# The last stage of a four-layer graph network: value, negative part and exponential summed by identity products on TensorE

## The chip, the cores and the metric

The kernel runs on one core of a Trainium2 chip. The metric is device time in microseconds (us); before the change it is 5312.65 us, the median of three runs (5309.31 to 5315.47). A profile is of one execution, 5313.6 us, whose span from the first to the last profiled instruction is 5311.8 us.

## The reference

Four graph layers follow one another on 50,000 nodes with 64 channels and 50,000 edges sorted by destination. Before each layer the node table is normalised over its channels and cut off at zero, and each layer's result is added to the table `x`. Only the end of the last layer bears on this case:

```python
agg = agg * (deg_in ** (-0.5))[:, None]   # sums over a node's edges
h = agg @ W + b
mean = jnp.mean(h, axis=0)                # over all nodes, for each channel
var = jnp.var(h, axis=0)
h = (h - mean) * jax.lax.rsqrt(var + BN_EPS) * gamma + beta
h = jax.nn.elu(h)                         # v where v > 0, else exp(v) - 1
return feature + h                        # and outside: x + that
```

## The kernel before

`build` runs the layers in order, each in stages that are separate programs for the five engines with semaphores between them; there is a barrier after each stage. The last stage is `finish`. All sums over edges are then in the SBUF tensor `acc`, and `x` plus the normalised table lies in DRAM (`x_d`).

`finish` treats the 50,000 nodes in 49 blocks (`NB`) of 1024 nodes; a block is a tile of 128 partitions by 512 columns of fp32. It goes over the blocks three times:

1. The first loop turns each block so that channels lie on partitions (64 channels of one half of the block's nodes and 64 of the other half), multiplies it by `W`, and writes `h` back to `acc` with a sum over the nodes (VectorE lines 2665 and 2672, TensorE lines 2754 and 2760, ScalarE line 2723). On TensorE a turn is `transpose`, and the product with `W` an ordinary `matmul`.
2. ScalarE alone goes over the blocks for the variance (line 2730). Some single-column steps then give `scale` and `shift` of the normalisation for each channel.
3. The last loop computes the elu, turns the blocks back, adds `x` and stores. It is the one that the change touches.

In the last loop a block `n` goes through these steps, with `v` the normalised value:

- VectorE line 2707: `y = v`, from `acc`, `scale` and `shift`.
- ScalarE line 2739: `neg = max(-v, 0)`; the tile lies in the memory of `fs`, and the trace names it `fs_f`. ScalarE line 2743: `e = exp(-neg)`; it lies in the memory of `aT`, and the trace names it `aT_f`.
- VectorE line 2710: `y = max(y, 0) + e`, in place. It counts up `r_done`.
- TensorE line 2770: four transposes of `y` into the PSUM tile `back`. Each takes every fourth column of `y`, so that four neighbouring nodes come to lie in one output row; its weights are 128 fp32 values of a partition that lie 16 bytes apart.
- VectorE line 2698 (`add_x`): `o = back - 1 + x`, one block behind the others. SyncE then stores `o` (line 2635), and every seventh block it loads seven blocks of `x`.

The tiles `y`, `neg`, `e` and `back` have two buffers each, `o` has four. Each engine works through its own list in order; nothing plans the order but the code.

Of the kernel before, what the change touches and what calls it, by code (L numbers as in the profile page):

```python
# [24 lines left out]
ALU = mybir.AluOpType  # L25
# [13 lines left out]
BLK = 4  # L39
# [2534 lines left out]
def finish(nc, S, out):  # L2574


    acc, acc3, deg_in, ident, x_d = S["acc"], S["acc3"], S["deg_in"], S["ident"], S["x_d"]
# [6 lines left out]
    with Phase(nc) as ctx:  # L2584
# [5 lines left out]
        def sem(n):  # L2590
            return ctx.sem((f"{n}_{name}"))
# [4 lines left out]
        def one(n, shape):  # L2596
# [7 lines left out]
        y = sb("y", [P, W])  # L2604
        sq, e, neg = y, aT, [f[:, :, :, :].rearrange("p t h c -> p (t h c)") for f in fs]
# [5 lines left out]
        back = [ctx.enter_context(nc.psum_tensor(f"back_{name}_{k}", [P, 2, BLK, C], F32)) for k in range(2)]  # L2611
# [1 line left out]
        s_d, s_v, s_sum, s_tot, s_a = sem("s_d"), sem("s_v"), sem("s_sum"), sem("s_tot"), sem("s_a")  # L2613
        scaled, turned, aT_ready, hp_ready, h_done, s_sq = (
            sem(n) for n in ("scaled", "turned", "aT_ready", "hp_ready", "h_done", "s_sq"))
        y_done, neg_done, e_done, r_done, back_ready, o_done = (
            sem(n) for n in ("y_done", "neg_done", "e_done", "r_done", "back_ready", "o_done"))
        x_in, o_out = sems("x_in", XS), sems("o_out", OR)

        def parts(n):  # L2620
# [5 lines left out]
        with nc.Block() as block:  # L2626
# [19 lines left out]
            @block.vector  # L2646
            def _(dve):
                chain = Chain(dve, s_v)
                chain(nc.vector.memset(sums[:, :], 0.0))
                chain(nc.vector.memset(squares[:, :], 0.0))  # L2650
                for half in range(2):
                    chain(nc.vector.tensor_tensor(fold[:, half * C:(half + 1) * C], ident[:, 0:C], ident[:, C:P], ALU.add))
                chain(nc.vector.tensor_scalar(din[:, :], deg_in[:, 0:TILES, 0], 1.0, None, ALU.max))
                dve.sem_inc(s_d, 1)
                dve.wait_ge(s_d, 2)
                nc.vector.reciprocal(din[:, :], din[:, :]).then_inc(s_d, 1)  # L2656
                dve.wait_ge(s_d, 3)

                for n in range(NB + 1):
                    k = n % 2  # L2660
                    if n < NB:
                        if n >= 2:
                            dve.wait_ge(turned, n - 1)
                        tiles = slice(n * 2 * BLK, (n + 1) * 2 * BLK)
                        nc.vector.tensor_tensor(fs[k][:, :, :, :].rearrange("p t h c -> p h t c"),  # L2665
                                                acc3[:, tiles, :].rearrange("p (h t) c -> p h t c", h=2),
                                                wide(din[:, tiles].rearrange("p (h t) -> p h t", h=2), 3, C), ALU.mult).then_inc(scaled, 1)
                    if n >= 1:
                        dve.wait_ge(turned, n)
                        if n >= 3:  # L2670
                            dve.wait_ge(hp_ready, n - 2)
                        nc.vector.tensor_copy(aT[1 - k][:, :], aTp[1 - k][:, :]).then_inc(aT_ready, 1)

                dve.wait_ge(h_done, NB + 1)
                chain(nc.vector.tensor_reduce(total, sums[:, :], AX.X, ALU.add))
                dve.sem_inc(s_sum, 1)
                dve.wait_ge(s_tot, 1)
                chain(nc.vector.tensor_scalar(mean, tot[:, 0:1], 1.0 / N, None, ALU.mult))
                chain(nc.vector.tensor_scalar(neg_mean, mean, -1.0, None, ALU.mult))
                dve.sem_inc(s_sum, 1)  # L2680
                dve.wait_ge(s_sq, NB + 1)
                chain(nc.vector.tensor_reduce(total, squares[:, :], AX.X, ALU.add))
                dve.sem_inc(s_sum, 1)
                dve.wait_ge(s_a, 1)
                chain(nc.vector.reciprocal(scale, std))
                chain(nc.vector.tensor_tensor(scale, scale, bn[:, 1:2], ALU.mult))
                chain(nc.vector.tensor_scalar(neg_scale, scale, -1.0, None, ALU.mult))
                chain(nc.vector.scalar_tensor_tensor(out=shift, in0=mean, scalar=neg_scale, in1=bn[:, 2:3], op0=ALU.mult, op1=ALU.add))
                chain(nc.vector.tensor_scalar(neg_shift, shift, -1.0, None, ALU.mult))
                dve.sem_inc(s_sum, 1)  # L2690

                def add_x(n):
                    g, k = n // XG, n % OR
                    dve.wait_ge(back_ready, n + 1)
                    dve.wait_ge(x_in[g % XS], 16 * (g // XS + 1))
                    if n >= OR:
                        dve.wait_ge(o_out[k], 16 * (n // OR))
                    nc.vector.scalar_tensor_tensor(out=o[k][:, :, :, :].rearrange("p h i c -> p (h i c)"),  # L2698
                                                   in0=back[n % 2][:, :, :, :].rearrange("p h i c -> p (h i c)"), scalar=-1.0,
                                                   in1=xin[g % XS][:, 2 * (n % XG):2 * (n % XG) + 2, :].rearrange("p h e -> p (h e)"),  # L2700
                                                   op0=ALU.add, op1=ALU.add).then_inc(o_done, 1)

                for n in range(NB):
                    k = n % 2
                    if n >= 2:
                        dve.wait_ge(back_ready, n - 1)
                    nc.vector.tensor_scalar(y[k][:, :], acc[:, n * W:(n + 1) * W], scale, shift, ALU.mult, ALU.add).then_inc(y_done, 1)  # L2707
                    dve.wait_ge(e_done, n + 1)
                    dve.wait_ge(y_done, n + 1)  # L2709
                    nc.vector.scalar_tensor_tensor(out=y[k][:, :], in0=y[k][:, :], scalar=0.0, in1=e[k][:, :],  # L2710
                                                   op0=ALU.max, op1=ALU.add).then_inc(r_done, 1)
                    if n >= 1:
                        add_x(n - 1)
                add_x(NB - 1)

            @block.scalar
            def _(act):
                act.wait_ge(s_d, 1)
                nc.scalar.activation(din[:, :], din[:, :], ACT.Sqrt).then_inc(s_d, 1)
                for n in range(NB):  # L2720
                    act.wait_ge(hp_ready, n + 1)
                    for rows, w in parts(n):
                        nc.scalar.activation(acc[rows, n * W:n * W + w], hp[n % 2][rows, 0:w], ACT.Identity, bias=bn[rows, 0:1],  # L2723
                                             accum_out=sums[rows, n:n + 1]).then_inc(h_done, 1)
                act.wait_ge(s_sum, 2)
                for n in range(NB):
                    if n >= 2:
                        act.wait_ge(s_sq, n - 1)
                    for rows, w in parts(n):
                        nc.scalar.activation(sq[n % 2][rows, 0:w], acc[rows, n * W:n * W + w], ACT.Square, bias=neg_mean[rows],  # L2730
                                             accum_out=squares[rows, n:n + 1]).then_inc(s_sq, 1)
                act.wait_ge(s_tot, 2)
                nc.scalar.activation(std, tot[:, 1:2], ACT.Sqrt, bias=S["eps"][:, 0:1], scale=1.0 / N).then_inc(s_a, 1)
                act.wait_ge(s_sum, 4)
                for n in range(NB):
                    k = n % 2
                    if n >= 2:
                        act.wait_ge(e_done, n - 1)
                    nc.scalar.activation(neg[k][:, :], acc[:, n * W:(n + 1) * W], ACT.Relu, bias=neg_shift, scale=neg_scale).then_inc(neg_done, 1)  # L2739
                    act.wait_ge(neg_done, n + 1)  # L2740
                    if n >= 2:
                        act.wait_ge(r_done, n - 1)
                    nc.scalar.activation(e[k][:, :], neg[k][:, :], ACT.Exp, scale=-1.0).then_inc(e_done, 1)  # L2743

            @block.tensor
            def _(pe):
                for n in range(NB + 1):
                    k = n % 2
# [14 lines left out]
                pe.wait_ge(s_sum, 3)  # L2763
                nc.tensor.matmul(tot[:, 1:2], fold[:, :], total, start=True, stop=True).then_inc(s_tot, 1)
                for n in range(NB):
                    pe.wait_ge(r_done, n + 1)
                    if n >= 2:
                        pe.wait_ge(o_done, n - 1)
                    for i in range(BLK):
                        tr = nc.tensor.transpose(back[n % 2][:, :, i, :],  # L2770
                                                 y[n % 2][:, :].rearrange("p (q i) -> p i q", i=BLK)[:, i, :], ident[:, :])
                    tr.then_inc(back_ready, 1)


# [24 lines left out]
```

## Time and profile before

| | |
|---|---|
| time, median of 3 runs | 5312.65 us |
| the profiled execution | 5313.6 us, span 5311.8 us |
| whole program, busy share | TensorE 71%, VectorE 64%, GpSimd 62%, ScalarE 51% |
| the last loop of `finish`, from 5209.50 us to the end | 102.30 us |
| busy in it | VectorE 86.22 us, ScalarE 66.86 us, TensorE 55.22 us, GpSimd 0 |
| granted TensorE clock in it | 0.50, that is 1.2 of 2.4 GHz |

The table's last rows come from a view that cuts the span into stretches. "PE" is TensorE's matrix products, a transpose being one of them, "PEld" its loads of the stationary operand ("weights"), DVE is VectorE, ACT is ScalarE and SP is SyncE. The records of TensorE's products overlap: a record runs from its issue to the modelled end of its result, so the distance between the starts of neighbours tells what one costs in a dense sequence, and the duration of one does not.

### The profile page before, as it was taken

How to read it: one execution, taken by the hardware profiler on the slowest of the kernel's cores; microseconds unless marked ns; L12 is line 12 of the kernel's file. 1: busy time of each engine (PE TensorE's matmuls, PEld its weight loads, DVE VectorE, ACT ScalarE, POOL GpSimd, SP SyncE). 2: the span in 40 equal slices, each digit the busy share in tenths (PEclk: the TensorE clock that was granted, in tenths of full speed). 3: DMA queues.
4: the chain of work that ended last, by engine and by line, in shares of the span. 5: the costliest groups of instructions: out<-in, count | busy, mean ns of one | idle time of the engine just before them, and what ended most of it. 6: DMA issues, size and time to landing. Idle time of an engine off the chain costs nothing. (4 is left out here: it accounts for less than half of the span.)

```text
span 5311.8 us, 130250 instructions
## 1 busy us (share of the span) xinstructions
PE 3756.7 (71%) x35399; PEld 2787.8 (52%) x35399; DVE 3400.6 (64%) x7082; ACT 2730.8 (51%) x6934; POOL 3309.9 (62%) x3318
## 2 busy tenths in 40 slices
PE   1088885688824999938987599996599892144464
PEld 1077765566623777726753277774477551133342
DVE  6767769588885333357879643333887889633366
ACT  1178876455564444427852144443588226633337
POOL 3777753577715666608869776662487787677710
PEclk6599998899967999969999899998799996555575
DMA  7366645554545444413334444443133334422214
GB/s 150 87 152 150 151 115 146 141 126 126 128 152 156 110 111 110 110 45 104 120 97 102 105 111 110 110 110 88 58 121 112 93 91 116 115 52 53 53 57 152
DMA packets 1086851, 583.54 MB, mean 110 GB/s; under 512 B 620249, under 2 KB 1023333, under 8 KB 1084946
## 3 DMA queue, kind: packets, MB, share of 16 engines
q1 hardware_dynamic: 928804, 466.20, 32.1%
q0 software_dynamic: 62976, 64.61, 6.7%
q10 hardware_dynamic: 94932, 51.22, 3.3%
q8 instruction: 45, 0.74, 0.1%
q14 instruction: 94, 0.77, 0.0%
HBM read 341.00 MB, written 240.17 MB: 109 GB/s over the span
## 5 line engine op out<-in xcount | busy, mean ns | idle before, releaser
L2026 ACT ACTIVATE leak_l<-tp_l,bcat 128x512 f32<-128x512 f32 x980 | 609.6, 685 | 744.8 <-PE tp_l L1994 744.8
L1192 POOL DMA_INDIRECT z_e<-h_d,src_i x784 | 787.9, 1005 | 239.0 <-issue 233.6
L1035 PE MATMUL part_e<-split_e,hot_e 128*128 128x128 f32 x2352 | 422.0, 336 | 469.6 <-DVE split_e L1007 431.4
L1994 PE MATMUL tp_l<-zT_l,wcat 64*128 64x256 f32 x3136 | 681.0, 384 | 5.1 <-DVE zT_l L2048 4.9
L1994 PE MATMUL tp_l<-zT_l,wswap_l 64*128 64x256 f32 x3136 | 678.4, 384 | 0.0
L1035 PEld LDWEIGHTS part_e<-split_e,hot_e 128*128 128x128 f32 x2352 | 374.2, 239 | 519.6 <-issue 465.9
L1192 POOL DMA_INDIRECT z_l<-g_d,src_i x392 | 401.4, 1024 | 224.1 <-PE zTp_l L1232 128.3
L2048 DVE COPY zT_l<-zTp_l 128x512 f32<-128x512 f32 x196 | 135.5, 691 | 632.3 <-PE zTp_l L1232 632.3
L1192 POOL DMA_INDIRECT z_l<-h_d,src_i x392 | 400.8, 1023 | 223.0 <-PE zTp_l L1232 127.2
L1994 PEld LDWEIGHTS tp_l<-zT_l,wcat 64*128 64x128 f32 x3136 | 503.2, 188 | 57.9 <-issue 36.6
L1994 PEld LDWEIGHTS tp_l<-zT_l,wswap_l 64*128 64x128 f32 x3136 | 503.2, 188 | 44.2
L989 ACT ACTIVATE hot_e<-iota_n,rel 128x128 f32<-128x128 f32 x980 | 318.2, 392 | 333.7 <-PE part_e L1035 294.2
L1691 POOL DMA_INDIRECT z_e<-h_d,src_i x392 | 370.2, 944 | 133.7 <-issue 118.9
L1060 DVE TENSOR_TENSOR acc<-acc,part_e 128x128 f32 x1176 | 335.8, 286 | 133.8 <-DVE acc L1060 7.2
L1100 PEld LDWEIGHTS part_m<-m_m,hot_m 128*128 128x128 f32 x3136 | 365.2, 192 | 87.7 <-DVE acc L1117 80.2
L1100 PE MATMUL part_m<-m_m,hot_m 128*128 128x128 f32 x3136 | 402.5, 282 | 2.2 <-ACT m_m L2308 1.0
L1087 ACT ACTIVATE hot_m<-iota_n,pair_m 128x256 f32<-128x256 f32 x784 | 334.4, 497 | 109.9 <-PE part_m L1100 107.1
L2323 DVE TENSOR_TENSOR prod_m<-xl_m,al 128x640 f32<-128x640 f32 x392 | 305.1, 820 | 33.2 <-PE xl_m L2283 11.7
L2551 DVE TENSOR_TENSOR prod_a<-xl_a,wself_a 128x640 f32<-128x640 f32 x392 | 303.8, 815 | 31.1 <-PE xl_a L2442 31.1
L1117 DVE TENSOR_TENSOR acc<-acc,part_m 128x140 f32 (+1 forms) x784 | 233.8, 298 | 106.1 <-DVE acc L1117 43.3
L2442 PE MATMUL xl_a<-wl,hT_a 64*128 64x320 f32 x1568 | 292.8, 472 | 10.9 <-DVE prod_a L2551 0.5
L2283 PE MATMUL xl_m<-wl,hs_m 64*128 64x320 f32 x1568 | 272.0, 466 | 34.4 <-DVE prod_m L2323 23.8
(416 smaller groups left out, 9520.8 us busy)
## 6 DMA issues: line engine op xcount, KB each, us to landing
m_d<-m_m SPq DMA_DIRECT2D x196, 256.0 KB
h_d<-h SPq DMA_DIRECT2D x56, 448.0 KB, 3.5
relb_e<-rel_d SPq DMA_DIRECT2D x196, 128.0 KB
near_e<-h_d SPq DMA_DIRECT2D x392, 64.0 KB
m_d<-m_e ACTq DMA_DIRECT2D x196, 128.0 KB
near_e<-g_d SPq DMA_DIRECT2D x392, 64.0 KB
relb_l<-rel_d SPq DMA_DIRECT2D x196, 128.0 KB
near_l<-h_d SPq DMA_DIRECT2D x392, 64.0 KB
```

The costliest lines, as they stand in the source:

```text
L989: ins = self.nc.scalar.activation(hot[:, t, :], self.S["iota_n"][:, 0:P], ACT.Abs, scale=-1.0, bias=self.S["rel"][:, ds(n * BLK + t, 1)])
L1035: mm = self.nc.tensor.matmul(part, self.hots[u % self.deep][:, t, :], self.split[u % 2][:, t, :, :], start=True, stop=True)
L1060: self.nc.vector.tensor_tensor(x, x, part, ALU.add).then_inc(self.added, 1)
L1087: ins = self.nc.scalar.activation(self.hots[k][:, t, :], self.S["iota_n"][:, :], ACT.Abs, scale=-1.0, bias=self.pair[:, ds(n * BLK + t, 1)])
L1100: mm = self.nc.tensor.matmul(self.parts[t // 2][:, t % 2, w, :], self.hots[k][:, t, w * P:(w + 1) * P], m[:, t, :], start=True, stop=True)
L1192: self.nc.gpsimd.indirect_dma_start(out=self.z[n % RINGS][:, t, :], out_offset=None, in_=self.source[0:(TILES + 1) * P, :], in_offset=bass ...
L1691: nc.gpsimd.indirect_dma_start(out=z[k][:, t, :], out_offset=None, in_=S["h_d"][0:(TILES + 1) * P, :], in_offset=bass.IndirectOffsetOnAxis ...
L1994: mm = nc.tensor.matmul(tp[:, bank, cols], left[rows, q, :], zT[r][rows, HALVES[not from_source]], start=(from_source or q > 2), stop=True ...
L2026: nc.scalar.activation(leak[k][:, q, :].rearrange("p (s x) -> p s x", s=2), of, ACT.Relu, bias=bcat[:, 0, q:q + 1], scale=1.0 - SLOPE).the ...
L2323: nc.vector.tensor_tensor(heads[:, 2 * q:2 * q + 2], xl[slot(u, q)][:, :, 0:HC].rearrange("p t (h c) -> p t h c", h=H), wide(al[:, ds(n * ...
L2442: mm = nc.tensor.matmul(xl[slot(u, q)][:, half, 0:HC], hT[u % 2][rows, q * P:(q + 1) * P], wl[rows, :], start=True, stop=True)
L2551: nc.vector.tensor_tensor(prod[k][:, 2 * q:2 * q + 2, :].rearrange("p t (h c) -> p t h c", h=H), xl[slot(u, q)][:, :, 0:HC].rearrange("p t ...
```

## The change

The add of `max(v, 0)` and `e` leaves VectorE. Since `max(v, 0) = v + neg`, the sum wanted is `y + neg + e`. TensorE forms it while it turns the block: where four transposes of `y` stood, there are now twelve ordinary products with the identity, three for each group of columns, that add up in PSUM. VectorE's line 2710 and the semaphore `r_done` are gone. ScalarE may overwrite `neg` and `e` of block `n` once block `n - 2` has been turned; TensorE waits for `y` and `e` of its block and for the `add_x` of block `n - 2`.

```diff
@@ VectorE @@
                     nc.vector.tensor_scalar(y[k][:, :], acc[:, n * W:(n + 1) * W], scale, shift, ALU.mult, ALU.add).then_inc(y_done, 1)
-                    dve.wait_ge(e_done, n + 1)
-                    dve.wait_ge(y_done, n + 1)
-                    nc.vector.scalar_tensor_tensor(out=y[k][:, :], in0=y[k][:, :], scalar=0.0, in1=e[k][:, :],
-                                                   op0=ALU.max, op1=ALU.add).then_inc(r_done, 1)
                     if n >= 1:
                         add_x(n - 1)
@@ ScalarE @@
                     if n >= 2:
-                        act.wait_ge(e_done, n - 1)
+                        act.wait_ge(back_ready, n - 1)
                     nc.scalar.activation(neg[k][:, :], acc[:, n * W:(n + 1) * W], ACT.Relu, bias=neg_shift, scale=neg_scale).then_inc(neg_done, 1)
                     act.wait_ge(neg_done, n + 1)
-                    if n >= 2:
-                        act.wait_ge(r_done, n - 1)
                     nc.scalar.activation(e[k][:, :], neg[k][:, :], ACT.Exp, scale=-1.0).then_inc(e_done, 1)
@@ TensorE @@
                 for n in range(NB):
-                    pe.wait_ge(r_done, n + 1)
                     if n >= 2:
                         pe.wait_ge(o_done, n - 1)
+                    pe.wait_ge(y_done, n + 1)
+                    pe.wait_ge(e_done, n + 1)
                     for i in range(BLK):
-                        tr = nc.tensor.transpose(back[n % 2][:, :, i, :],
-                                                 y[n % 2][:, :].rearrange("p (q i) -> p i q", i=BLK)[:, i, :], ident[:, :])
-                    tr.then_inc(back_ready, 1)
+                        for part in (y, neg, e):
+                            mm = nc.tensor.matmul(back[n % 2][:, :, i, :], part[n % 2][:, :].rearrange("p (q i) -> p i q", i=BLK)[:, i, :], ident[:, :],
+                                                  start=(part is y), stop=(part is e))
+                    mm.then_inc(back_ready, 1)
```

On TensorE, at the start of the last loop, the program before has four transposes a block (`tot_f` are the two small products that end the statistics):

```order
L2760 MATMUL hp_f_0<-aT_f_0,w3 128x512
L2762 MATMUL tot_f<-col_f,fold_f 128x1
L2764 MATMUL tot_f<-col_f,fold_f 128x1
L2770 MATMUL back_f_0<-ident,y_f_0 128x2x64 x4
L2770 MATMUL back_f_1<-ident,y_f_1 128x2x64 x4
```

At the same place the changed program has, for the first of the four column groups of block 0:

```order
L2754 MATMUL hp_f_0<-aT_f_0,w3 128x512
L2756 MATMUL tot_f<-col_f,fold_f 128x1
L2758 MATMUL tot_f<-col_f,fold_f 128x1
L2766 MATMUL back_f_0<-ident,y_f_0 128x2x64
L2766 MATMUL back_f_0<-ident,fs_f_0 128x2x64
L2766 MATMUL back_f_0<-ident,aT_f_0 128x2x64
```

The last three rows stand four times for each block. Nothing ahead of the last loop has moved but in its line numbers.

On VectorE, from the last step of the statistics on, the program before has three instructions a block:

```order
L2689 TENSOR_SCALAR col_f<-col_f 128x1
L2707 TENSOR_SCALAR y_f_0<-acc,col_f 128x512
L2710 SCALAR_TENSOR_TENSOR y_f_0<-y_f_0,aT_f_0 128x512
L2707 TENSOR_SCALAR y_f_1<-acc,col_f 128x512
L2710 SCALAR_TENSOR_TENSOR y_f_1<-y_f_1,aT_f_1 128x512
L2698 SCALAR_TENSOR_TENSOR acc<-back_f_0,xin_f_0 128x512
```

The changed program has two, and so stands at the first `add_x`, which waits for TensorE's first block, with two values of `y` already made:

```order
L2689 TENSOR_SCALAR col_f<-col_f 128x1
L2707 TENSOR_SCALAR y_f_0<-acc,col_f 128x512
L2707 TENSOR_SCALAR y_f_1<-acc,col_f 128x512
L2698 SCALAR_TENSOR_TENSOR acc<-back_f_0,xin_f_0 128x512
L2707 TENSOR_SCALAR y_f_0<-acc,col_f 128x512
```

## Rows read from the trace of the kernel before

**Rows 1.** Busy time by stretch: whole last loop, 30 us of it
```profile
core 0: us, PE busy (x) PEld busy (x) DVE busy (x) ACT busy (x) POOL busy (x), PEclk, DMA share, GB/s
5209.50:5311.80 102.30, 55.22 (x196) 35.61 (x196) 86.22 (x147) 66.86 (x99) 0.00 (x0) 0.50 0.60 198
5230.00:5260.00 30.00, 17.00 (x62) 11.00 (x61) 26.50 (x46) 20.14 (x31) 0.00 (x0) 0.50 0.82 264
```
**Rows 2.** Groups of instructions in the last loop
```profile
line engine op names shapes xcount | busy us, mean ns | idle before us <-releasers
L2770 PE MATMUL back_f<-ident,y_f 128*128 128x128 f32 x196 | 55.2, 435 | 44.2 <-DVE y_f L2710 44.2
L2739 ACT ACTIVATE fs_f<-acc,col_f 128x512 f32<-128x512 f32 x49 | 39.2, 800 | 1.1 <-DVEq L2690 1.1
...
L2710 DVE SCALAR_TENSOR_TENSOR y_f<-y_f,aT_f 128x512 f32<-128x512 f32 x49 | 33.9, 692 | 7.7 <-ACT aT_f L2743 2.9
L2698 DVE SCALAR_TENSOR_TENSOR acc<-back_f,xin_f 128x512 f32<-128x512 f32 x49 | 33.5, 685 | 4.8 <-DMA out_dram<-acc 3.0 <-PE back_f L2770 1.8
L2743 ACT ACTIVATE aT_f<-fs_f 128x512 f32<-128x512 f32 x49 | 30.9, 631 | 27.0 <-DVE y_f L2710 26.8
L2707 DVE TENSOR_SCALAR y_f<-acc,col_f 128x512 f32<-128x512 f32 x49 | 26.4, 539 | 0.2 <-DVE col_f L2689 0.2
```
**Rows 3.** In order of time (start us, us, engine, line): VectorE amid the loop
```profile
5288.43 0.54 DVE L2707 TENSOR_SCALAR y_f<-acc,col_f 128x512 f32<-128x512 f32 x1
...
5289.68 0.69 DVE L2698 SCALAR_TENSOR_TENSOR acc<-back_f,xin_f 128x512 f32<-128x512 f32 x1
...
5290.28 0.54 DVE L2707 TENSOR_SCALAR y_f<-acc,col_f 128x512 f32<-128x512 f32 x1
```
**Rows 4.** In order of time: the loop's first block and its last
```profile
5212.35 0.69 DVE L2710 SCALAR_TENSOR_TENSOR y_f<-y_f,aT_f 128x512 f32<-128x512 f32 x1 [2.18 <-ACT aT_f L2743]
...
5213.09 1.13 PE L2770 MATMUL back_f<-ident,y_f 128*128 128x128 f32 x4 [4.95 <-DVE y_f L2710]
...
5307.20 0.42 PE L2770 MATMUL back_f<-ident,y_f 128*128 128x128 f32 x1
5307.66 0.69 DVE L2698 SCALAR_TENSOR_TENSOR acc<-back_f,xin_f 128x512 f32<-128x512 f32 x1 [0.62 <-PE back_f L2770]
```
**Rows 5.** Groups in the first loop: the 49 products with `W`
```profile
L2760 PE MATMUL hp_f<-aT_f,w 128*128 128x512 f32 x98 | 51.1, 605 | 0.0
```
**Rows 6.** In order of time: dense products, PE alone, three stretches
```profile
5286.61 0.63 PE L2770 MATMUL back_f<-ident,y_f 128*128 128x128 f32 x2
...
5006.57 1.27 PE L1035 MATMUL part_e<-split_e,hot_e 128*128 128x128 f32 x5
...
2599.94 1.73 PE L1100 MATMUL part_m<-m_m,hot_m 128*128 128x128 f32 x14
```
**Rows 7.** Line by line, same stretches: durations min/median/max ns
```profile
L2770 PE MATMUL back_f<-ident,y_f x196: 417/418/491, 5213.1 to 5307.2; 128*128 128x128 f32 x196
...
L1035 PE MATMUL part_e<-split_e,hot_e x5: 421/421/421, 5006.6 to 5007.4; 128*128 128x128 f32 x5
L1035 PEld LDWEIGHTS part_e<-split_e,hot_e x5: 333/333/333, 5006.6 to 5007.4; 128*128 128x128 f32 x5
...
L1100 PE MATMUL part_m<-m_m,hot_m x14: 275/275/275, 2599.9 to 2601.4; 128*128 128x128 f32 x14
```
**Rows 8.** Weight loads at a dense sequence's start
```profile
5005.98 0.50 PEld L1035 LDWEIGHTS part_e<-split_e,hot_e 128*128 128x128 f32 x2 [3.21 <-issue]
```
**Rows 9.** Busy time by stretch, as rows 1: four other stretches
```profile
5103.30:5106.90 3.60, 3.57 (x10) 2.30 (x11) 2.99 (x5) 0.00 (x0) 0.00 (x0) 0.50 1.09 348
5107.00:5170.00 63.00, 62.23 (x285) 36.38 (x283) 59.42 (x92) 38.11 (x98) 0.00 (x0) 1.00 0.15 47
...
5002.00:5012.00 10.00, 4.15 (x18) 3.57 (x18) 3.65 (x10) 3.81 (x10) 7.56 (x9) 0.50 0.22 52
2600.00:2601.60 1.60, 1.60 (x16) 1.58 (x15) 1.49 (x3) 1.52 (x3) 1.36 (x3) 1.00 0.59 207
```

More of the change, by code:

```diff
@@ L2615, in finish @@
             sem(n) for n in ("scaled", "turned", "aT_ready", "hp_ready", "h_done", "s_sq"))
-        y_done, neg_done, e_done, r_done, back_ready, o_done = (
-            sem(n) for n in ("y_done", "neg_done", "e_done", "r_done", "back_ready", "o_done"))
+        y_done, neg_done, e_done, back_ready, o_done = (
+            sem(n) for n in ("y_done", "neg_done", "e_done", "back_ready", "o_done"))
         x_in, o_out = sems("x_in", XS), sems("o_out", OR)
```

## The prediction, written before the changed kernel ran

> **What bounds the kernel now.** I read the busy times by stretch first. In the last loop, 102.30 us long, VectorE is busy 86.22 us, ScalarE 66.86, TensorE 55.22, and TensorE's clock is granted at 0.50, that is 1.2 GHz [rows 1]. The groups of instructions tell who waits: TensorE was idle 44.2 us for line 2710 of VectorE and ScalarE's exponential 26.8 us for the same line, while VectorE's own waits are 2.9, 3.0 and 1.8 us, named in its rows [rows 2]. So VectorE sets the pace, and the order of time gives it: from one `y` to the next 5290.28 - 5288.43 = 1.85 us a block [rows 3], 49 x 1.85 = 90.7 us. A cheaper block on VectorE is worth something here only while no other engine needs more than 1.85 us a block.
>
> **The change, part by part.** *VectorE* loses 49 instructions of 0.692 us [rows 2]. What is left is 0.539 + 0.685 = 1.22 us a block. *ScalarE* keeps 0.800 + 0.631 = 1.43 us a block at most. *The stores and loads* ran at a share of 0.82 where a block took 1.85 us [rows 1], so they need at least 0.82 x 1.85 = 1.52 us. Those three alone would allow a gain of up to 0.33 x 49 = 16 us. *TensorE* takes the work over, and its cost is the point.
>
> How many passes? A transpose leaves one record: 49 x 4 = 196 [rows 2]. An ordinary fp32 product leaves two: the first loop's 49 products have 98 records [rows 5], each with its own weight load. Twelve products a block are therefore 24 passes, 49 x 24 = 1176 where there were 196. I count on two passes for the identity too, since it is fp32 like every other operand there.
>
> What does a pass cost? A record's duration overlaps its neighbours, so I take the extent of a dense run less one duration, over the steps in it. At 1.2 GHz: transposes of this very line (0.63 - 0.418) / 1 = 0.212 us, ordinary products of line 1035 (1.27 - 0.421) / 4 = 0.212 us. At 2.4 GHz, line 1100: (1.73 - 0.275) / 13 = 0.1119 us [rows 6, 7]. The clocks of these stretches are 0.50 for the first two and 1.00 for the third [rows 1, 9]. So a block is 24 x 0.212 = 5.1 us or 24 x 0.1119 = 2.69 us, both above the 1.85 us of now: TensorE becomes the bound either way.
>
> Which clock? Line 1035 stays at 0.50 where its products come in bursts, TensorE busy 4.15 of 10 us. Line 1100, dense, has 1.00. The first loop of this stage began at 0.50 and had 1.00 some 3.6 us later, with TensorE busy nearly all the time [rows 9]. In the changed loop TensorE never waits once it is the bound: after block n - 2 ends, VectorE needs 1.22 us for `add_x` and the next `y`, and ScalarE 1.43 us for its two steps, both beside block n - 1, which takes 2.69 us. The waits at a block's start (for `y`, `e` and the `add_x` two blocks back) are thus met long before; what is queued behind them on TensorE is only the next block. So I take 0.50 for 3.6 us and 1.00 after that. Transposes of this loop kept 0.50 although TensorE was busy 55.22 of 102.30 us [rows 1]. [...]
>
> Does the 16-byte step cost? The weights of the new products are read with that step. At 1.2 GHz it costs nothing: 0.212 us with it (line 2770) and without (line 1035). No row shows it at 2.4 GHz. Lower end: nothing again, 0.1119 us. Upper end: the load keeps its time of the lower clock. Two loads of line 1035 at a burst's start take 0.50 us, less a duration of 0.333 us [rows 7, 8]: 0.17 us from one to the next, which would be the pass. I take the lower end, because the nearest row is that of the stepped load itself, which lost nothing, and because a load lies beside the pass ahead of it and shows only where it is the longer one.
>
> The sum. TensorE starts when the first exponential is done, where line 2710 started: 5212.4 us, not 5213.09 [rows 4]. At half clock 3.6 / 0.212 = 17 passes; the other 1159 x 0.1119 = 129.7 us; then the result of the last, 0.275 - 0.112 = 0.16 us. End 5212.4 + 3.6 + 129.7 + 0.16 = 5345.9 us, against 5307.20 + 0.42 = 5307.62 us before [rows 4]. What follows, one `add_x` and its store, stays: 5311.8 - 5307.6 = 4.2 us. So +38.2 us: 5313.6 + 38.2 = 5351.8 us for the profiled execution, which is 0.95 us over the median of the runs. **I predict 5351 us, 0.7% slower.** Its own range is 5345 to 5358: a quicker rise of the clock gives 2 us back, and a bubble of half a pass at each block would add 49 x 0.056 = 2.7 us, a rise twice as late 1.8 us.
>
> **The rivals.**
> *The stepped load costs at full clock.* Pass 0.17 us from the upper end above: 1159 x 0.17 = 197 us instead of 129.7, 67 us more: 5418 us. For it: no dense row at 2.4 GHz has such a step. Against it: the equal 0.212 us. [...]
> *The clock stays at 0.50.* 1176 x 0.212 = 249.3 us from 5212.4: end 5461.9, +154.3 us: 5467 us. For it: the loop's transposes kept that clock. Against: dense products had 1.00 in two stretches [rows 9].
> *Not slower: an identity product is one pass.* Then 12 x 0.1119 = 1.34 us a block, TensorE is below all the others, and the transfers' 1.52 us set the pace: 16 us less, 5296 us. It decides from 16 passes a block down, where 16 x 0.1119 = 1.79 us is under 1.85. For it: a transpose, which is a product with the identity as well, is one pass. Against it: every ordinary fp32 product in the rows has two. With one pass and a stepped load of 0.17 us it would be 2.04 us a block, 9 us slower.
>
> **How the numbers follow.** Forecast 0.69, stepped load 0.18, half clock 0.06, one pass 0.06 (0.04 of it with the gain, 0.01 near no change, 0.01 with the stepped load and slower), and 0.01 for what I haven't thought of, put near no change. The range of 8 in 10 needs more than the forecast's own, so it goes from 5343 to the stepped load's 5420. What a measurement can tell here is about 0.2%, 11 us. Faster by more: 0.04. Within: 0.01 + 0.01 = 0.02. Slower by more: 0.69 + 0.18 + 0.06 + 0.01 = 0.94.
>
> **What would show it.** In the profile after: 1176 records of TensorE on the new line, without idle time between blocks, busy for nearly all of some 135 us; granted clock 1.00 in the loop but for its first few us; 112 ns from pass to pass, against 165 or so if the step costs; VectorE's `add_x` and ScalarE's line 2739 each waiting over 1 us a block for TensorE; everything ahead of 5209 us unchanged. I am wrong if the records are 588, if the clock is 0.50 amid the loop, or if TensorE sits idle at the starts of blocks.

## The result, and the profile after

The changed kernel takes 5492.51 us (median of four runs, 5490.85 to 5495.53) against 5314.06 us for the kernel before on the same chip: a ratio of 1.0333, 95% interval 1.0321 to 1.0345. The change costs 178 us. The prediction said slower, and rightly so, but by 38 us and with an upper end of 5420 us.

The profiled execution's span is 5493.7 us, 181.9 us more than before. It reaches the last loop 2.4 us later than the other did, so some 179.5 us belong to that loop. The busy times by stretch, with columns as in [rows 1]: the whole loop, three microseconds at its start, and a long piece of its middle.

```profile
5212.00:5493.70 281.70, 274.64 (x1176) 274.48 (x1176) 56.31 (x98) 71.93 (x99) 0.00 (x0) 0.98 0.22 72
...
5215.00:5218.00 3.00, 3.00 (x13) 3.00 (x14) 0.00 (x0) 1.09 (x2) 0.00 (x0) 0.50 0.00 0
5260.00:5400.00 140.00, 140.00 (x601) 140.00 (x601) 28.68 (x51) 36.10 (x51) 0.00 (x0) 1.00 0.29 94
```

TensorE is busy from its first pass to its last, with 1176 records, and its clock is at 1.00 but for the start. VectorE fell from 86.22 to 56.31 us, as the change meant. So the number of passes, the density and the clock came as foretold. What did not is the price: 274.64 / 1176 = 0.2335 us a pass. The groups of instructions of the loop, as in [rows 2], with one of the three alike groups of products and one of the three of weight loads:

```profile
L2766 PE MATMUL back_f<-ident,y_f 128*128 128x128 f32 x392 | 123.7, 398 | 4.3 <-ACT aT_f L2737 4.3
...
L2766 PEld LDWEIGHTS back_f<-ident,fs_f 128*128 128x128 f32 x392 | 110.3, 329 | 0.0
...
L2735 ACT ACTIVATE fs_f<-acc,col_f 128x512 f32<-128x512 f32 x49 | 39.8, 813 | 195.5 <-PE back_f L2766 194.4 <-DVEq L2690 1.1
L2698 DVE SCALAR_TENSOR_TENSOR acc<-back_f,xin_f 128x512 f32<-128x512 f32 x49 | 33.9, 691 | 221.9 <-PE back_f L2766 221.9
```

Where TensorE waited 44.2 us for VectorE, VectorE's `add_x` now waits 221.9 us for TensorE and ScalarE 194.4 us. TensorE itself waits once, 4.3 us, for the first exponential. In order of time, two passes to a row: weight loads while the clock was at 0.50, then products at 1.00 (start, duration).

```profile
5215.78 0.56 PEld L2766 LDWEIGHTS back_f<-ident,aT_f 128*128 128x128 f32 x2
5216.25 0.56 PEld L2766 LDWEIGHTS back_f<-ident,y_f 128*128 128x128 f32 x2
...
5250.44 0.63 PE L2766 MATMUL back_f<-ident,fs_f 128*128 128x128 f32 x2
5250.91 0.63 PE L2766 MATMUL back_f<-ident,aT_f 128*128 128x128 f32 x2
5251.37 0.63 PE L2766 MATMUL back_f<-ident,y_f 128*128 128x128 f32 x2
```

At either clock a pair starts 0.47 us after the last, 0.233 us a pass. A pass that costs the same at a granted clock of 0.50 and of 1.00 is not bound by that clock. That pointed to what feeds it: the weights, read with a step of 16 bytes. The rivals were the output, written in two runs of 64, and the adding up of three products in PSUM.

### The profile page after: what moved, and what is told of

It reads as the page before. It is cut to its first block and busy times, and to the rows that moved or that the text cites. A ratio compares the mean times of both kernels' runs of the same rounds, so it can differ in the third digit from the quotient of the medians.

```text
span 5493.7 us, 132067 instructions
## 1 busy us (share of the span) xinstructions
PE 3997.4 (73%) x36379; PEld 3045.3 (55%) x36379; DVE 3367.7 (61%) x7033; ACT 2735.8 (50%) x6934; POOL 3313.3 (60%) x3318
```

## Experiments

Times of single runs are marked as such; the others are medians with the ratio to the kernel before and its 95% interval. In all, the kernel before had a median of 5313.1 to 5313.4 us beside them. The edits are shown in extract: `...` and the comments stand for what is left out.

**Packed weights, the same result.** `y` and `neg` are stored with their columns grouped, so that a product's 128 weights are neighbours; `e`, made from `neg`, has the same order.

```diff
-y[k][:, :], acc[:, n * W:(n + 1) * W]
+y[k][:, :].rearrange("p (i q) -> p i q", i=BLK), acc[:, n * W:(n + 1) * W].rearrange("p (q i) -> p i q", i=BLK)
 # neg alike; and in the products
-part[n % 2][:, :].rearrange("p (q i) -> p i q", i=BLK)[:, i, :]
+part[n % 2][:, i * P:(i + 1) * P]
```

> The changed kernel with y and neg stored with their columns grouped (both read acc with a step of four values and write in order), so that the weights of the twelve products are 128 neighbouring values. The result is the same. Theory 1 (the 16-byte step of the weight load sets the 233 ns a pass): 112 ns a pass at clock 1.00, 24 x 0.112 = 2.69 us a block, span about 142 us shorter than the changed kernel's 5493.7, time about 5350 us, 0.7% slower than before. Theory 2 (the pass is slow for its output in two runs of 64 or for adding three products up in PSUM): still 233 ns, about 5492 us. VectorE's y and ScalarE's neg may take longer for the stepped read; they have 2.69 us a block for 1.2 and 1.4 us, so that shows only in their rows.

Measured: 5351.87 us, ratio 1.0073 (1.0057 to 1.0090). TensorE in order of time, then the two groups that now read with a step:

```profile
5250.31 0.39 PE L2766 MATMUL back_f<-ident,aT_f 128*128 128x128 f32 x2
5250.53 0.39 PE L2766 MATMUL back_f<-ident,y_f 128*128 128x128 f32 x2
5250.76 0.39 PE L2766 MATMUL back_f<-ident,fs_f 128*128 128x128 f32 x2
```
```profile
L2735 ACT ACTIVATE fs_f<-acc,col_f 128x512 f32<-128x512 f32 x34 | 45.5, 1339 | 25.1 <-PE back_f L2766 23.9 <-DVEq L2690 1.1
...
L2707 DVE TENSOR_SCALAR y_f<-acc,col_f 128x512 f32<-128x512 f32 x34 | 25.7, 757 | 0.2 <-DVE col_f L2689 0.2
```

0.225 us a pair, 0.112 us a pass, and 141 us of the 178 are gone by this edit alone. The other 39 us are the price of 24 passes, 2.69 us a block against 1.85. At the loop's start, where the clock was 0.50, the packed passes stood 0.21 us apart (0.42 us a pair), not much closer than the stepped 0.233:

```profile
5220.91 0.63 PE L2766 MATMUL back_f<-ident,aT_f 128*128 128x128 f32 x2
5221.33 0.63 PE L2766 MATMUL back_f<-ident,y_f 128*128 128x128 f32 x2
```

The step isn't free where it went: ScalarE's instruction rose from 800 to 1339 ns and VectorE's from 539 to 757 [rows 2]. Both still wait for TensorE, VectorE's `add_x` 70.3 us and ScalarE 34.1 us over the loop, so it costs nothing here.

**Output in one run.** Stepped weights, but 128 neighbouring PSUM columns for each group.

```diff
-back[n % 2][:, :, i, :]
+back[n % 2][:, :, :, :].rearrange("p h i c -> p (h i c)")[:, i * P:(i + 1) * P]
```

> The changed kernel, weights stepped as there, but each group's output written to 128 neighbouring PSUM columns instead of two runs of 64; the nodes of a block come out in another order. Theory 1 (the step of the weight load): no change, 233 ns a pass, about 5492 us. Theory 2 (the output pattern): 112 ns a pass, about 5350 us.

Measured: 5497.62 us (one run).

```profile
5250.21 0.63 PE L2766 MATMUL back_f<-ident,aT_f 128*128 128x128 f32 x2
5250.67 0.63 PE L2766 MATMUL back_f<-ident,y_f 128*128 128x128 f32 x2
5251.14 0.63 PE L2766 MATMUL back_f<-ident,fs_f 128*128 128x128 f32 x2
```

The pairs stay 0.465 us apart. The output pattern has no part in the 0.233 us, and the packed run, which adds three products up just the same, has cleared the accumulation.

**A step of two values.**

```diff
-.rearrange("p (q i) -> p i q", i=BLK)[:, i, :]
+.rearrange("p (b q i) -> p b i q", b=2, i=2)[:, i // 2, i % 2, :]
```

> The changed kernel with weights a step of two values (8 bytes) apart instead of four: two of them share 16 bytes. Nodes come out in another order. Theory 1a (each new 16 bytes is paid for): half of 233 = 117 ns or the 112 ns of packed weights, whichever is longer, 5350 to 5357 us. Theory 1b (any step is slow): 233 ns, about 5492 us. Theory 2 (output, accumulation): 233 ns.

Measured: 5356.94 us (one run).

```profile
5250.20 0.40 PE L2766 MATMUL back_f<-ident,aT_f 128*128 128x128 f32 x2
5250.44 0.40 PE L2766 MATMUL back_f<-ident,y_f 128*128 128x128 f32 x2
5250.68 0.40 PE L2766 MATMUL back_f<-ident,fs_f 128*128 128x128 f32 x2
```

And the busy times of a longer stretch:

```profile
5222.00:5290.00 68.00, 68.00 (x579) 68.00 (x579) 27.60 (x49) 34.92 (x49) 0.00 (x0) 1.00 0.54 175
```

68 / 579 = 0.117 us a pass, half of that with the step of four and 5 ns above the packed pass. The time in all is within the spread of the packed kernel's runs (5350.77 to 5359.20 us). A step alone is not slow. The price goes with the number of 16-byte pieces that a load touches: 64 here, 128 with the step of four. At this loop's start, at clock 0.50, the pairs stood 0.43 us apart (six of them from 5211.45 to 5213.58 us), 0.213 us a pass, which is the packed kernel's 0.21: the step of two doesn't show there.

**A step of eight values.**

```diff
-part[n % 2][:, :].rearrange("p (q i) -> p i q", i=BLK)[:, i, :]
+acc[:, m:m + 2 * W].rearrange("p (q i) -> p i q", i=2 * BLK)[:, 2 * i + (part is e), :]   # m = min(n, NB - 2) * W
```

> The changed kernel with the weights of the twelve products taken 8 values (32 bytes) apart; so long a step needs 1024 columns, so they are read from the table of h instead of y, neg and e, whose instructions and waits stay. What is summed is then not the elu. With packed weights a pass was 112 ns, with a step of two values 118, of four 233. Theory 1a (each new 16 bytes that a load touches is paid for, and no more): 128 of them again, 233 ns a pass, about 5492 us. Theory 1c (the price grows with the step): 466 ns a pass, 1176 x 0.233 = 274 us more, about 5766 us.

Measured: 5497.90 us (one run). The group of products and the busy times, in 68 us of the loop:

```profile
L2766 PE MATMUL back_f<-ident,acc 128*128 128x128 f32 x288 | 68.6, 401 | 0.0
```
```profile
5222.00:5290.00 68.00, 68.00 (x288) 68.00 (x288) 13.76 (x24) 17.34 (x24) 0.00 (x0) 1.00 0.23 74
```

68 / 288 = 0.236 us a pass: the same as with the step of four, and it is again 128 pieces. From a step of 16 bytes to one of 32 the price did not grow. If it goes by pieces, this run and the step of two also fix their size: with pieces of 32 bytes this step would have cost twice the step of four, with pieces of 8 bytes the step of two would have cost as much as the step of four.

**Twelve transposes.** Why did the step cost the old transposes nothing?

```diff
-mm = nc.tensor.matmul(back[n % 2][:, :, i, :], part[n % 2]..., ident[:, :], start=(part is y), stop=(part is e))
+mm = nc.tensor.transpose(back[n % 2][:, :, i, :], part[n % 2]..., ident[:, :])
```

> The changed kernel with the twelve ordinary products replaced by twelve transposes with the same stepped weights, each of the three overwriting the last, so that only e is turned and y and neg are left out of the sum. 588 records instead of 1176. Theory 1 in its narrow form (only the load of an ordinary fp32 product is slow with a step): 112 ns a pass if the clock rises, 1.34 us a block, below ScalarE's 1.43, and the transfers' 1.52 us set the pace: about 5300 us; at clock 0.50, 12 x 0.213 = 2.56 us a block, about 5345 us. Theory 1 in its wide form (any stepped load costs 233 ns, or half of that as it is read once): 12 x 0.233 = 2.8 us a block, about 5355 us at either clock, or 12 x 0.117 = 1.40 us.

Measured: 5309.36 us (one run). In order of time: at the loop's start, where the clock was 0.50, then within a later block at 1.00; and the stretch from 5222 us:

```profile
5215.00 0.42 PE L2766 MATMUL back_f<-ident,aT_f 128*128 128x128 f32 x1
5215.21 0.42 PE L2766 MATMUL back_f<-ident,y_f 128*128 128x128 f32 x1
...
5255.62 0.28 PE L2766 MATMUL back_f<-ident,aT_f 128*128 128x128 f32 x1
5255.74 0.28 PE L2766 MATMUL back_f<-ident,y_f 128*128 128x128 f32 x1
5255.86 0.28 PE L2766 MATMUL back_f<-ident,fs_f 128*128 128x128 f32 x1
```
```profile
5222.00:5290.00 68.00, 58.43 (x446) 55.09 (x445) 41.92 (x74) 52.88 (x74) 0.00 (x0) 1.00 0.78 251
```

A stepped transpose takes 0.12 us at clock 1.00, half of a stepped ordinary pass. A packed one took 0.109 us at that clock, in the first loop of the kernel before: the extent of four less the 0.273 us that one record lasts, over three steps, (0.60 - 0.273) / 3.

```profile
5118.72 0.60 PE L2754 MATMUL aTp_f<-ident,fs_f 128*128 128x128 f32 x4
```

So the step costs a transpose some 10% at 1.00. At 0.50 it shows nothing: a stepped transpose takes 0.21 us in this run and in the kernel before [rows 6, 7], and so does a packed one, (1.27 - 0.421) / 4 = 0.212 by five of line 2754 from 5103.60 us on. The row on which the prediction leaned was a transpose's row at the low clock. (The time is some 9 us above the 5300 us expected: a block took 68 / 37 = 1.84 us, by VectorE's 74 instructions at two a block, with TensorE idle in part. In that stretch `add_x` waited 10.1 us for stores and 15.9 us for TensorE; what set the pace is not shown.)

**One ordinary product for each transpose, in the kernel before.**

```diff
-tr = nc.tensor.transpose(back[n % 2][:, :, i, :], y[n % 2]..., ident[:, :])
+tr = nc.tensor.matmul(back[n % 2][:, :, i, :], y[n % 2]..., ident[:, :], start=True, stop=True)
```

> The kernel before with its four transposes a block replaced by four ordinary products with the identity, nothing else: VectorE still forms the sum, the step of the weights stays. Theory 1: two passes each of 233 ns, 8 x 0.233 = 1.87 us a block where the transposes took 4 x 0.213 = 0.85; that is just over VectorE's 1.85 us, and add_x, which stands one block behind in VectorE's list, will wait for it: 2.0 us a block, about 8 us slower, 5314 to 5328 us. Had the products kept the transposes' price (two passes of 0.212 us, 1.7 us a block, or 0.112 at the full clock), TensorE would stay below VectorE: within 5 us of before. The clock tells nothing here, 0.50 or 1.00.

Measured: 5323.03 us, ratio 1.0017 (1.0008 to 1.0026). Busy times, then who waited for whom, in the same 68 us:

```profile
5222.00:5290.00 68.00, 66.78 (x263) 62.98 (x263) 59.46 (x99) 43.75 (x66) 0.00 (x0) 0.97 0.72 232
```
```profile
PEld back_f L2770 <- DVE y_f L2710: 4.3, 16, 0.4
DVE acc L2698 <- PE back_f L2770: 4.3, 16, 0.4
```

33 blocks (VectorE's 99 instructions at three a block) in 68 us are 2.06 us each, with TensorE busy 66.78 us of them, and it and VectorE waiting for each other by turns. Even without the three-fold sum, eight stepped passes, 8 x 0.233 = 1.87 us, already reach VectorE's 1.85 us.

**`y` on GpSimd.** If VectorE bounds the loop of the kernel before, there is an engine idle that could take something from it.

```diff
+            @block.gpsimd
+            def _(pool):
+                pool.wait_ge(s_sum, 4)
+                for n in range(NB):
+                    k = n % 2
+                    if n >= 2:
+                        pool.wait_ge(back_ready, n - 1)
+                    nc.gpsimd.tensor_scalar(y[k][:, :], acc[:, n * W:(n + 1) * W], scale, shift, ALU.mult, ALU.add).then_inc(y_done, 1)
 # and on VectorE
-                    if n >= 2:
-                        dve.wait_ge(back_ready, n - 1)
-                    nc.vector.tensor_scalar(y[k][:, :], ...).then_inc(y_done, 1)
```

> The kernel before with line 2707 (y = v) moved from VectorE to GpSimd, which is idle in the last loop; transposes, line 2710 and everything else stay. If VectorE's 1.85 us a block are the bound of before, a block then costs the larger of VectorE 1.22, ScalarE 1.43 and the transfers' 1.52 us: 49 x 0.33 = 16 us at most, 5297 to 5304 us. GpSimd's own price is not in the trace for this form: an addition of two operands on 128x512 took it 1.27 us, so it may come to 1.6 us a block through the two buffers of y, 5301 us. If VectorE and GpSimd slow each other down on SBUF, no gain: 5313 us.

Measured: 5302.23 us, ratio 0.9977 (0.9968 to 0.9986). Groups, then the stretch:

```profile
L2720 POOL TENSOR_SCALAR y_f<-acc,col_f 128x512 f32<-128x512 f32 x39 | 31.7, 813 | 37.2 <-PE back_f L2776 37.2
...
L2698 DVE SCALAR_TENSOR_TENSOR acc<-back_f,xin_f 128x512 f32<-128x512 f32 x39 | 26.7, 685 | 13.3 <-DMA out_dram<-acc 13.2
```
```profile
5222.00:5290.00 68.00, 43.37 (x154) 28.17 (x155) 49.66 (x78) 51.77 (x78) 31.43 (x39) 0.50 0.79 257
```

39 blocks in 68 us, 1.74 us each instead of 1.85; GpSimd needs 0.81 us for one, and `add_x` waits 13.2 us for stores, in four waits, where the whole loop of before had 3.0 us [rows 2]. This kernel beats both others, the one before by 11 us, 0.2%.

**One exponential, too.** On top of that edit, ScalarE does one step a block instead of two:

```diff
-nc.scalar.activation(neg[k][:, :], acc[:, n * W:(n + 1) * W], ACT.Relu, bias=neg_shift, scale=neg_scale)...
-nc.scalar.activation(e[k][:, :], neg[k][:, :], ACT.Exp, scale=-1.0)...
+nc.scalar.activation(e[k][:, :], acc[:, n * W:(n + 1) * W], ACT.Exp, bias=shift, scale=scale)...
 # GpSimd: v + 1; VectorE:
-in0=y[k][:, :], scalar=0.0, in1=e[k][:, :], op0=ALU.max, op1=ALU.add
+in0=e[k][:, :], scalar=1.0, in1=y[k][:, :], op0=ALU.min, op1=ALU.max
```

> As the kernel with y on GpSimd, and ScalarE makes one exponential of v straight from the table instead of neg and e; GpSimd makes v + 1, and VectorE's line 2710 takes max(min(e, 1), v + 1), the same elu plus one. ScalarE is then 0.8 us a block. If the transfers' 1.52 us are the bound with y on GpSimd, nothing is gained on that kernel (within 3 us); if ScalarE's 1.43 us and its waits are, 3 to 8 us more.

Measured: 5300.70 us, ratio 0.9977 (0.9967 to 0.9988): no different from the last one.

```profile
L2745 ACT ACTIVATE aT_f<-acc,col_f 128x512 f32<-128x512 f32 x39 | 31.8, 814 | 37.4 <-DVE y_f L2707 37.4
L2698 DVE SCALAR_TENSOR_TENSOR acc<-back_f,xin_f 128x512 f32<-128x512 f32 x39 | 26.7, 685 | 13.2 <-DMA out_dram<-acc 13.1
```

ScalarE now idles 37.4 us of the 68, and still 39 blocks pass. It was not the bound; the waits for stores are the same 13 us. That the stores are what bounds these two kernels is likely from that, but no run shows it.

## Why the prediction was wrong, by its steps

- *VectorE bounds the loop, 1.85 us a block.* Right: taking an instruction off it without loading TensorE made the loop faster (`y` on GpSimd, 11 us by the medians).
- *1176 passes, two to a product; TensorE becomes the bound and never waits; the clock is at 0.50 for the first few microseconds, then 1.00; the tail stays 4.2 us.* Right, by the rows of after (clock 0.50 from 5215 to 5218 us, 1.00 from 5260 to 5400) and by the packed run: with 0.112 us a pass it took 5351.87 us, against a sum of 5351. (So close a match is partly luck: the four runs lie 8 us apart.) The count of two holds in three loops, each record with a weight load of its own: line 2760's 49 products left 98 records and 98 loads, the 588 of the changed kernel 1176 and 1176, the 196 of the kernel with one product for each transpose 392 and 392. Transposes left one each: 196 in the kernel before, 588 in the run of twelve.
- *"Does the 16-byte step cost? ... I take the lower end."* This is the step that failed: the term for one pass, with the price of the step put at nothing. A pass costs 0.233 us and not 0.1119: 1159 x (0.2333 - 0.1119) = 141 us, and with the 38 of the sum 179 us, the measured difference of the loop. The reason given, that line 2770 lost nothing to the step, compared unlike things: a stepped transpose with a packed ordinary product, at the low clock, where packed transposes take 0.212 us too; at 1.00 a stepped transpose took 0.12 us, half of a stepped ordinary pass. The other reason, that a load lies beside the pass ahead of it and shows only where it is the longer one, fits the runs: in 63.00 us of the first loop products were busy 62.23 us and loads 36.38 [rows 9], and the step of two cost nothing at clock 0.50 (0.213 us a pass against 0.21) but 5 ns at 1.00. By that reading the load was the longer one with the step of four. None of the three signs named for being wrong came (588 records, a clock of 0.50, idle starts of blocks): the sign was the 0.233 us from pass to pass, beyond both values that the prediction gave.
- *The upper end of a pass, 0.17 us,* was no bound. It was the distance of two packed loads at the low clock, taken for what a stepped load could cost at most. A bound from above would have had to come from a stepped load of an ordinary product, and the trace has none; "no row shows it" should have opened the range beyond that, at least to the half-clock rival's 5467 us, which was left outside as well.
- *The rival "the stepped load costs at full clock"* is what happened, given 0.18, and with under half of its price: it foretold 67 us on top of the forecast where 141 came. What the four runs show is 0.112 us a pass packed, 0.117 with two values to 16 bytes, 0.233 with one, 0.236 with one and a wider step. An estimate from them, 0.233 / 128 = 1.8 ns for each 16-byte piece, gives 0.117 us for the 64 pieces of the step of two, as measured. That the step "costs nothing" at the low clock was true of transposes only; in the changed kernel an ordinary pass took 0.233 us at a clock of 0.50 too, where a packed one took 0.21.
- *The clock.* The rise was right, so the half-clock rival fell, though its 5467 us lies nearest to what was measured. That the loop's transposes had kept 0.50 was not for their being transposes: twelve a block, TensorE busy 58.43 of 68 us, had the clock at 1.00, where four a block, busy 17.00 of 30 us [rows 1], had 0.50. The prediction's 1.2 and 2.4 GHz stand for these granted clocks of 0.50 and 1.00; a frequency is in no row and no run.
- *The rival "an identity product is one pass"* fell: the changed kernel has 1176 records. Its price rested on a reading that does not hold: the transfers' "at least 1.52 us" is the share of one stretch. Over the whole loop it is 0.60 x 102.30 / 49 = 1.25 us a block [rows 1], and with `y` on GpSimd 0.79 x 1.74 = 1.38 us. The forecast's sum doesn't use it.

## What to carry to other kernels

Before turning a transpose into ordinary products, count passes (an ordinary product left two records here, a transpose one) and look at how the weights lie in memory: with a step of 16 bytes each pass here cost 0.233 us at either clock, twice a packed one's 0.112 at the full clock. Pack the operand where an engine with slack writes it; here even that left the change 0.7% slower, for it doubles the passes of each turn and turns three tiles where one was. And an equality read at the low clock says nothing on the high one: stepped and packed transposes both took 0.212 us at 0.50, and 0.12 against 0.109 at 1.00.

## What the runs showed of the hardware

- The price of a pass of an ordinary product went with the 16-byte pieces that its load of 128 fp32 weights touches. At clock 1.00 a pass took 0.233 to 0.236 us with 128 pieces, 0.117 with 64, and 0.112 when packed. At 0.50 it took 0.233 us with 128 pieces, 0.213 with 64, and 0.21 when packed.
- A pass of a transpose took 0.12 us at 1.00 with a step of 16 bytes and 0.109 us packed, and 0.212 us at 0.50 with either. Why the step costs an ordinary product so much more stays open.
- Transposes alone had the full clock: twelve a block, TensorE busy 58.43 of 68 us, had 1.00.
- ScalarE and VectorE took longer with a step of 16 bytes on the read side as well: 800 to 1339 ns and 539 to 757 ns for 128x512 fp32 (their writes were in order).
